# Wide TensorE form, with query columns and output products, in every item of a chunked linear-attention kernel

### Which function is being tuned?

```python
def step(S, inp):
    qt, kt, vt, at, gft = inp
    bs1 = jnp.einsum('bhk,bhkv->bhv', kt, S)
    S1 = S + at[..., :, None] * bs1[..., None, :]
    S2 = jnp.exp(gft)[..., None] * S1
    bs2 = jnp.einsum('bhk,bhkv->bhv', kt, S2)
    S3 = S2 + at[..., :, None] * bs2[..., None, :] + kt[..., :, None] * vt[..., None, :]
    o = jnp.einsum('bhk,bhkv->bhv', qt, S3)
    return (S3, o)
...
out3 = jnp.stack([z, z, o], axis=2).reshape(B, 3 * N, H, HD)
out = out3[:, -N:]
```

### What does the change do?

The branches that made TensorE's form depend on queries go. The products, inverse rows, maps and advances are always wide, ScalarE copies the wider rows and maps, and the transfers of `gq` are wide. VectorE's work on queries and ScalarE's copies of outputs stay in the items that have them. The query columns of `lqx`, `rec` and `gq` are zeroed once and remain zero while there are no queries; the outputs made from them are not read.

```diff
--- before.py
+++ after.py
@@ -785,7 +785,7 @@
             def out_right(i, p, has_q):
                 j = i * NP + p
                 b = p % 2
-                w = PU * (RWQ if has_q else HD)
+                w = PU * RWQ
                 sp.wait_ge(tm_ready, j + 1 + 1)
                 settle(sp, passed_sp)
                 sp.dma_start(scratch["lv"][bass.ds(i, 1), :, p, :].rearrange("a p x -> p (a x)"),
@@ -806,7 +806,7 @@
 
             def load_maps(c, p, out_q):
                 jo = c * NP + p
-                w = PU * (RWQ if out_q else HD)
+                w = PU * RWQ
                 sp.wait_ge(m_full, 2 * jo + 1)
                 settle(sp, passed_sp)
                 sp.dma_start(ld2[:].rearrange("p u x -> p (u x)"), scratch["lv"][bass.ds(c, 1), :, p, :].rearrange("a p x -> p (a x)")).then_inc(maps_in, 16)
@@ -874,7 +874,7 @@
                 ins.then_inc(pool_setup, 1)
                 pool.wait_ge(pool_setup, n[0] + 1)
 
-            for t in (lqx, rr[1], vm, tl, rec, mb, ysb, scur, eye):
+            for t in (lqx, rr[1], vm, tl, rec, gq, mb, ysb, scur, eye):
                 link(pool.memset(t[:], 0.0))
             for t in (lmask, qmask, cmask):
                 link(pool.memset(t[:], 1.0))
@@ -940,7 +940,7 @@
                 act.sem_inc(swapped, 1)
 
             def body(i, has_q, make, solve, out, out_q, next_q):
-                yw = RWQ if out_q else HD
+                yw = RWQ
 
                 def exponents(i, p):
                     j = i * NP + p
@@ -1108,7 +1108,7 @@
 
                 ch.link(dve.tensor_tensor(gam[:].unsqueeze(2), gfirst, gsec, ALU.mult))
                 dve.wait_ge(store1[b], pair(i, p) * 16 * STORES1 + 1)
-                w = RWQ if has_q else HD
+                w = RWQ
                 gqv = gq[:, b, 0:PU * w].rearrange("p (u x) -> p u x", x=w)
                 if has_q:
                     dve.tensor_tensor(gqv[:, :, HD:HD + SUB], qv[:, :, 0:SUB], f9[:, :, 0, 1:SUB1], ALU.mult)
@@ -1186,13 +1186,13 @@
             PRODUCTS_AT = {3: (0, 2), 4: (2, 2), 5: (4, 2), 6: (6, 2), 10: (8, 3), 11: (11, 3), 12: (14, 2)}
             MAPS_AT = {7: (0, 0, 3), 8: (0, 3, 3), 9: (0, 6, 2), 13: (1, 0, 3), 14: (1, 3, 3), 15: (1, 6, 2)}
 
-            def advance(jb, k, out_q):
+            def advance(jb, k):
                 if k % RB == 0:
                     pe.wait_ge(m_read, jb * 2 + k // RB + 1)
                     settle(pe, passed_pe)
                 pe.wait_ge(s_done, jb * PU + k + 1 + 1)
                 settle(pe, passed_pe)
-                for x, w, m0 in ((0, HD, 0),) + (((2 * HD * (k % OB + 1), CH, HD),) if out_q else ()):
+                for x, w, m0 in ((0, HD, 0), (2 * HD * (k % OB + 1), CH, HD)):
                     for h, side in enumerate(sides):
                         y = x + h // 2 * HD
                         last = nc.tensor.matmul(psP[side.start:side.start + w, y:y + HD], mb[side, k, h // 2, m0:m0 + w],
@@ -1212,8 +1212,8 @@
 
                     def products(first, n):
                         for u in range(first, first + n):
-                            for ps, o, k, x, n in ((psD, u // RB * 512 + u % RB * LQ, 0, 0, LQ if has_q else MI),
-                                                   (psC, u * (CH + SUB), 1, LQ, CH + SUB if has_q else CH)):
+                            for ps, o, k, x, n in ((psD, u // RB * 512 + u % RB * LQ, 0, 0, LQ),
+                                                   (psC, u * (CH + SUB), 1, LQ, CH + SUB)):
                                 for r in heads:
                                     last = nc.tensor.matmul(ps[r, o:o + n], rr[k][r, u], lqx[r, u, x:x + n],
                                                             start=True, stop=True)
@@ -1265,7 +1265,7 @@
 
                     for k in range(PU):
                         if out:
-                            advance(jo, k, out_q)
+                            advance(jo, k)
                             if k in Y_AT:
                                 y_products(*Y_AT[k])
                         if make and k in PRODUCTS_AT:
@@ -1294,7 +1294,7 @@
 
             def last():
                 for k in range(PU):
-                    advance(ITEMS * NP, k, True)
+                    advance(ITEMS * NP, k)
 
             pe.wait_ge(setup, 2 + 1)
             run(pe, body, last)
```

### Where does the old version spend its time?

How to read it: one execution, slowest core, us unless ns; L and a number is a source line. 1 busy time by engine, 2 the same in 40 slices (tenths; PEclk the granted TensorE clock), 3 DMA queues, 4 the chain that set the end, 5 groups by cost and what they waited for, 6 DMA issues and landing times. The chain is left out here.

```text
span 4494.8 us, 220692 instructions
## 1 busy us (share of the span) xinstructions
PE 3667.2 (82%) x96612; PEld 2632.9 (59%) x96612; DVE 2478.8 (55%) x4413; ACT 1930.0 (43%) x4724; POOL 643.9 (14%) x321
## 2 busy tenths in 40 slices
PE   5999399998228899999999989888888888876454
PEld 2444144443227787777777877777776777665222
DVE  3555334343596575575665676876876877000333
ACT  3666255554213434434434434555454544332342
POOL 3666345464200000000000000000000000000000
PEclk9999699999555555555555556999898988766677
DMA  2333323232334344443444544655655654222221
GB/s 73 115 115 116 121 74 117 95 114 95 128 122 159 127 160 141 141 159 136 150 148 141 168 144 140 194 177 174 192 175 161 192 171 134 81 76 58 82 81 41
DMA packets 341577, 582.85 MB, mean 130 GB/s; under 512 B 96612, under 2 KB 182544, under 8 KB 341329
## 3 DMA queue, kind: packets, MB, share of 16 engines
q1 hardware_dynamic: 338261, 574.66, 39.0%
q10 hardware_dynamic: 3068, 5.59, 0.3%
HBM read 278.86 MB, written 267.74 MB: 122 GB/s over the span
## 5 line engine op out<-in xcount | busy, mean ns | idle before, releaser
L1198 PE MATMUL c_psP<-c_scur,c_mb 64*32 64x32 f32 (+1 forms) x24832 | 933.4, 216 | 226.5 <-ACT c_scur L933 158.4
L933 ACT ACTIVATE c_scur<-c_psP 128x64 f32<-128x64 f32 x2047 | 453.9, 222 | 1347.5 <-PE c_psP L1198 1298.0
L1198 PEld LDWEIGHTS c_psP<-c_scur,c_mb 64*32 64x32 f32 (+1 forms) x24832 | 679.9, 120 | 366.9 <-issue 264.4
L1218 PE MATMUL c_psD<-c_lqx,c_rr 32*32 32x32 f32 (+1 forms) x16384 | 511.5, 233 | 190.6 <-DVEq L1103 171.9
L1251 PEld LDWEIGHTS c_psM<-c_ysb,c_ld 32*64 32x64 f32 x16384 | 477.9, 184 | 131.8 <-issue 71.8
L1218 PEld LDWEIGHTS c_psD<-c_lqx,c_rr 32*32 32x32 f32 x16384 | 391.7, 131 | 246.8 <-issue 204.8
L1251 PE MATMUL c_psM<-c_ysb,c_ld 32*64 32x32 f32 (+1 forms) x16384 | 523.3, 265 | 0.3
L1218 PE MATMUL c_psC<-c_lqx,c_r 32*32 32x16 f32 (+1 forms) x16384 | 471.7, 203 | 4.2 <-issue 4.2
L771 DVE TENSOR_TENSOR c_tmp<-c_tl 128x120 f32<-128x120 f32 (+14 forms) x480 | 408.1, 850 | 56.2 <-DVE c_rec L1122 42.1
L913 POOL COPY c_save<-c_save 128x64 f32<-128x64 f32 x34 | 13.5, 398 | 2963.4 <-ACTq L940 2960.6
L1218 PEld LDWEIGHTS c_psC<-c_lqx,c_r 32*32 32x32 f32 x16384 | 423.4, 138 | 5.2 <-issue 4.8
(11 more groups left out here) (284 smaller groups left out, 5784.9 us busy)
## 6 DMA issues: line engine op xcount, KB each, us to landing
lv_scr<-c_lv SPq DMA_DIRECT2D x128, 512.0 KB, 5.8
c_ld<-lv_scr SPq DMA_DIRECT2D x128, 512.0 KB
rec_scr<-c_rec SPq DMA_DIRECT2D x128, 384.0 KB, 4.2
c_rc<-rec_scr SPq DMA_DIRECT2D x128, 384.0 KB, 3.6
c_src<-src_scr SPq DMA_DIRECT2D x64, 656.0 KB, 6.1
c_src<-src_scr SPq DMA_DIRECT2D x64, 528.0 KB, 5.9
c_tt<-c_ttr SPq DMA_DIRECT2D x128, 256.0 KB, 2.7
gq_scr<-c_gq SPq DMA_DIRECT2D x64, 384.0 KB, 7.0
```

The costliest lines, as they stand in the source:

```text
L933: act.activation(scur[:, (k + 1) % 2], psP[:, 0:2 * HD], ACT.Copy).then_inc(s_done, 1)
L1198: last = nc.tensor.matmul(psP[side.start:side.start + w, y:y + HD], mb[side, k, h // 2, m0:m0 + w], scur[side, k % 2, h // 2 * HD:(h // 2 ...
L1218: last = nc.tensor.matmul(ps[r, o:o + n], rr[k][r, u], lqx[r, u, x:x + n], start=True, stop=True)
```

### How fast was the old version?

| | |
|---|---|
| time, median of 3 runs | 4471.57 us (4465.61 to 4479.2) |
| profiled execution: time, span | 4496.51 us, 4494.8 us |
| TensorE matmul busy | 3667.2 us (82%) |
| TensorE weight load busy | 2632.9 us (59%) |
| VectorE busy | 2478.8 us (55%) |
| ScalarE busy | 1930.0 us (43%) |
| costliest line, the advance (L1198), matmuls | 24832, 933.4 us busy |
| DMA | 582.85 MB, mean 130 GB/s |

### Did it help?

Run time went up by 11.8%.

The kernel took 5,015.55 us (median of 4 runs, 4,981.72 to 5,031.26) against 4,475.39 us: 1.118 times the time before, 95% interval 1.113 to 1.123. The forecast was 4,342 us.

What follows compares the result with a forecast made beforehand. TensorE was taken to set the pace in items 2 to 9. Terms of -89 (last group's pace), -44 (no output copies or query masks) and +3 (wider copies, transfers) gave -130 us from 4,475.39: 4,342 us, range 4,290 to 4,410.

Steps and rivals of the forecast that it cites:

- The step that failed: Items 2 to 9: given the last group's TensorE instruction stream, eight intervals fall from 1,411 to at most 1,322 us, 89 less.
- terms for columns, copies and transfers of data: Items 2 to 9: absent output copies and query masks save 44 us; wider copies, larger transfers, items 0 and 1 return 3.
- The clock rises with the wide form: TensorE, items 2 to 9: granted clock rises from 0.54 as at item 10, where it averages 0.93; zero columns change nothing.
- 1,411 - 89 - 44: Eight intervals, items 2 to 9: 1,411 us before, 89 less at the last group's pace, 44 less without output copies and masks.
- The named way to the other side: Items 2 to 9: clock stays low with zero columns, so added columns cost time, about 4,735 us; slower was given 0.10.
- eight times 8.3 + 28: Per item at the low clock: wide products cost 8.3 us, other wide forms 28; eight intervals grow 280 us less 17.

### Why was the prediction wrong?

**Main cause.** The extra matmuls of the wide advance lengthen TensorE's inner loop from 1,364 to 1,620 instructions. TensorE's code arrives in pieces of 256 instructions (16 KB transfers; stops 2 beyond each multiple of 256 into the loop). In items 2 to 6 the loop happens to start two instructions before a piece ends and touches eight pieces instead of seven; it is then loaded again in nearly every pass, 304 transfers in the stretch of its 40 passes, with 31 stops of 8 to 11 us at the jumps back. Eight idle instructions ahead of the loop, which change nothing but its place, took the kernel from 5,016 to 4,370 us; one idle instruction, which leaves the loop astride, left it at 5,021. The narrow loop started at the same two instructions but touched only seven pieces, by 2 + 5 x 256 + 82, so the place cost nothing before.

**The step that failed** was that items 2 to 9 get the instruction stream of items 10 and later and therefore at most their 165 us. The stream was the same, its address was not. Items 2 to 6 took 285 us each, items 7 to 9, whose copies of the same loop start 5 or 11 instructions inside a piece, 159 to 171. The sum had terms for columns, copies and transfers of data, and none for the code itself.

**Where the 643 us of items 2 to 6 went.** With the loop astride, 31,760 matmuls took 1,425 us; with the loop moved, 782. TensorE's idle time accounts for 362 us of it (453 against 91): waits without a releaser on the advance grew by 406 us, from 16.0 to 422.5, and other waits shrank. The other 281 us are the clock: those matmuls were busy for 971.58 us at a mean granted clock of 0.63 and for 690.88 us at 0.98.

```profile
PE c_psP L1198 <- issue: 422.5, 146, 11.1
```

Three lines of the timeline of the kernel after show how a stop brings the lower level back:

```profile
1722.41 0.43 PE L1198 MATMUL c_psP<-c_scur,c_mb 64*32 64x32 f32 x16
...
1733.70 0.64 PE L1198 MATMUL c_psP<-c_scur,c_mb 64*32 64x32 f32 x16 [10.48 <-issue]
...
1752.25 0.43 PE L1198 MATMUL c_psP<-c_scur,c_mb 64*32 64x32 f32 x16
```

The same 16 matmuls last 0.43 us before the stop, 0.64 us behind it and 0.43 us again later in the pass; the granted clock was 1.00 from 1716 to 1723 us, 0.50 from 1734 to 1744 and 1.00 from 1753 to 1759. So a stop of 10 us is paid twice, once idle and once at the 1.2 GHz level.

**What held.** The clock rises with the wide form although the columns are zero: 0.54 in the narrow stage, 0.92 in items 7 to 9, and 0.98 in items 2 to 6 once the loop was moved. The page "TensorE: Matmul & The Clock Gate" of the Trainium skill says under "Part 1: The HAM clock gate" that the slow clock is the default and activity releases it; the trace has both levels, but TensorE was busy for 92% of the narrow stage at 0.54 and for 88% of the wide one at 0.98, so its busy time alone does not tell them apart. The pace also held: with the loop moved, the eight intervals from item 2 to item 10 took 1,276 us (saves at 1390.22 and 2665.84 us), where the sum forecast 1,411 - 89 - 44 = 1,278. That it came within 3 us is in part luck: the forecast was about 160 us for each of the eight, the runs gave 156 for items 2 to 6 and 165 for items 7 to 9. The kernel then took 4,369.5 us, 27 over the 4,342 forecast; in items 10 to 16 it needed 1,010 us instead of 992, which goes with nine code transfers at the start of each of items 11 to 14.

**The named way to the other side** was a clock that stays low with the zero columns, at about 4,735 us (its sum is slightly off: eight times 8.3 + 28 is 290, not 280, which gives some 4,745). The direction came about, the mechanism did not: the kernel was slower although the wide form does raise the clock, and the low mean of 0.63 in items 2 to 6 came from the stops.

**What the page before could have said.** The kernel before has 69 code transfers, and none in the passes of items 2 to 6 (none between 1393 and 2240 us). That this loop stayed loaded was visible; that this loop had 2 + 82 instructions outside five full pieces, and that 256 more would fill an eighth, takes a count of its instructions and places.

### What carries over to other kernels?

Before lengthening a long inner loop on TensorE, count its instructions (four to a matmul in f32 here) and the 256-instruction pieces that it touches at its place; here loops that touched seven stayed loaded, and loops that went 39 or more instructions into an eighth did not. When waits end with "issue" at fixed places of a loop and the instruction queue's transfers grow with the passes, move the code by a few idle instructions before judging the change: the same change was 11.8% slower or 2.5% faster for want of eight of them. When equal work runs at two paces in two copies of a loop, the copy is the suspect, not the work.

### What did the runs show of the hardware that was not expected?

- A loop of 1,620 TensorE instructions that touches seven pieces made no code transfer in 755 us of passes (2 at their end, for the code behind it); touching eight it made 304 in 1,425 us, more than seven a pass. That the piece ahead is fetched and pushes out the first one would explain it, but no run tested how pieces are replaced. In item 3 and later some passes went through without a stop (1,705 to 1,723 us), which stays unexplained.
- Eight pieces are not the limit as such. The loop over items 10 to 14, whose round has 186 instructions outside the inner loop, touches eight pieces as well. In the kernel after it goes 31 instructions into the eighth, and its four jumps back loaded nothing again (no transfer from 3,314 to 4,106 us); in the kernel before, also 31, one of the four did. With eight idle instructions ahead of the loops of the kernel after it goes 39 into the eighth, with 100 ahead of those of the kernel before 131, and all four jumps did. No run tested where between 31 and 39 the limit lies.
- The page "Runtime: NRT & Kernel Launch" of the Trainium skill gives, under "Instruction fetch mechanics", an instruction memory of 128 KiB for PE, or 2,048 instructions, filled in blocks of 16 KiB, and calls the cost of crossing a block mostly hidden. The block size agrees with the transfers (5.90 MB / 360). The cost does not agree for this loop while it is loaded again: in its first passes of items 2 and 3, stops at crossings took 0.3 to 1.8 us.
- Idle instructions alone, with no matmul changed, made the kernel before 15% slower: 5,162 us for 230 of them, against 4,503 for 100.
